# Two-layer adaLN attention and mixture of experts: when layer 1's row slots come free, and where its second tile list is made

### Which function is being tuned?

```python
# layer 1; mod, ga, gb from silu(c) @ wmod
h = _layernorm(x) * (1 + ca) + sa
x = x + ga * attention(h, W_qkv)
h = _layernorm(x) * (1 + cb) + sb
indices = argmax(softmax(h @ Wr + br))
out = 0
for i in range(8):
    xi = h * (indices == i)[..., None]
    out = out + (relu(xi @ W1[i] + b1[i]) @ W2[i] + b2[i])
x = x + gb * out
```

### What does the change do?

1. The load into row slot t % 8 waits until VectorE has finished the output of tile t - 8, and no longer until the scatter of that output has ended.
2. That scatter takes its token numbers from a new tile `to`, into which VectorE copies them, one column for each output tile, as it makes the output. VectorE still waits for the scatter of tile t - 8 before it writes output tile t and the column.
3. The last two parts of the second list (`route(1, 1, 6)`, `route(1, 1, 7)`), which VectorE did after the outputs of tiles 1 and 2, are done ahead of the output of tile 0.

```diff
         pad = sb("pad", [P, ROW1])
+        to = sb("to", [P, 8])
         yg = sb("yg", [P, RING, 2, D])
...
                     t = q * 4 + r
                     if t >= 8:
-                        sp.wait_ge(st[1][t % 8], 16 * (t // 8))
+                        sp.wait_ge(y_ready[1], BIAS + (t - 7))
                     sp.dma_start(xt1[:, t % 8, :], xs_d[1][bass.ds(at[r], P), :]).then_inc(ld[1][t % 8], 16)
                     load_w1(1, q, r, e[r], t < 4)
...
                 pool.wait_ge(y_ready[1], BIAS + t + 1)
                 g.indirect_dma_start(out=out.rearrange("b s d -> (b s) d"),
-                                     out_offset=bass.IndirectOffsetOnAxis(ap=xt1[:, t % 8, D:D + 1].bitcast(I32), axis=0),
+                                     out_offset=bass.IndirectOffsetOnAxis(ap=to[:, t % 8:t % 8 + 1].bitcast(I32), axis=0),
                                      in_=yt[1][:, t % 8, :], in_offset=None, bounds_check=NB * S - 1, oob_is_err=False).then_inc(st[1][t % 8], 16)
...
                 if t >= 8:
                     dve.wait_ge(st[1][t % 8], 16 * (t // 8))
                 y, x = yt[1][:, t % 8, :], xt1[:, t % 8, :]
+                v.tensor_copy(to[:, t % 8:t % 8 + 1], x[:, D:D + 1])
                 link(v.tensor_tensor(y, ps_o[:, r % 2, 0:D], tile(B2[1], e), ALU.add))
...
                     for part in (1, 2, 3):
                         route(1, 2, part)
-                    quad(1, 0, [lambda: (route(1, 2, 4), route(1, 2, 5)), lambda: route(1, 1, 6), lambda: route(1, 1, 7)])
+                    route(1, 1, 6)
+                    route(1, 1, 7)
+                    quad(1, 0, [lambda: (route(1, 2, 4), route(1, 2, 5))])
                     quad(1, 1, [lambda: route(1, 2, 6), lambda: None, lambda: route(1, 2, 7)])
```

### What did one profiled run look like?

The page is one execution under the profiler, slowest core; times in us unless marked ns, Lnnn a source line. Parts: engine busy times, 40 slices in busy tenths (PEclk is TensorE's granted clock), DMA queues, the critical chain, the costliest instruction groups (busy, mean ns, idle before and its releaser), DMA issues.

```text
span 559.9 us, 12915 instructions
## 1 busy us (share of the span) xinstructions
PE 465.8 (83%) x3333; PEld 398.4 (71%) x3334; DVE 333.5 (60%) x1266; ACT 319.0 (57%) x983; POOL 282.6 (50%) x334
## 2 busy tenths in 40 slices
PE   3899994987589889899999899999886487779992
PEld 1477773666488879899869756777665486678992
DVE  2676657588255661353135959999998857224441
ACT  1567773566376756566637577777555154346661
POOL 6254334466248376320554678775347256535442
PEclk9999998899699999999999999999999689779996
DMA  6099300111458686688957331221014677967760
GB/s 191 9 286 307 131 19 1 37 58 57 132 151 242 178 250 209 195 258 255 265 146 205 94 101 37 58 57 39 20 63 174 224 231 244 286 204 224 243 217 7
DMA packets 73518, 85.48 MB, mean 153 GB/s; under 512 B 8956, under 2 KB 51927, under 8 KB 73460
## 3 DMA queue, kind: packets, MB, share of 16 engines
q1 hardware_dynamic: 66036, 67.98, 41.2%
q0 software_dynamic: 7424, 16.81, 9.1%
HBM read 59.00 MB, written 22.08 MB: 145 GB/s over the span
## 4 chain that ended last, share of the span: by engine, by line
DVE 22%; PE 21%; DMA 7%; issue 5%; POOL 3%; SPq 1%; ACT 1%; POOLq 0%; DVEq 0%; ACTq 0%
PE ps_s L708 9%; PE ps_o L715 8%; DVE acc L1427 3%; DMA out_dram<-probT,xt 3%; DMA xt<-xs_scratch 2%; DVE negm L1395 2%; POOL xs_scratch L927 2%; DVE stats L1325 2%; PE ps_a L700 2%; PE ps_s L555 1%; DVE R L1407 1%; DMA prob<-xs_scratch 1%; DVE newton L1238 1%; DVE newton L1237 1%; DVE mv L1328 1%
## 5 line engine op out<-in xcount | busy, mean ns | idle before, releaser
L1146 ACT ACTIVATE V<-ps_s,b1T 128x128 f32<-128x128 f32 x448 | 128.2, 369 | 69.8 <-PE ps_s L708 69.0
L715 PE MATMUL ps_o<-W,V 128*128 x896 | 122.4, 281 | 10.4 <-ACT V L1146 6.8
L927 POOL DMA_INDIRECT xs_scratch<-R,slot x96 | 94.7, 986 | 67.0 <-DVE slot L1514 37.5
L708 PE MATMUL ps_s<-xT,W 128*128 128x128 f32 x896 | 126.2, 287 | 0.0
L715 PEld LDWEIGHTS ps_o<-W,V 128*128 128x128 f32 x896 | 111.8, 196 | 12.6 <-issue 12.2
L708 PEld LDWEIGHTS ps_s<-xT,W 128*128 128x128 f32 x896 | 115.8, 202 | 0.6
L938 POOL DMA_INDIRECT yg<-ys_scratch,yslot x64 | 62.8, 982 | 57.2 <-DMA ys_scratch<-yt 28.2
L611 PEld LDWEIGHTS ps_o<-V,probT 128*128 128x128 f32 x512 | 67.5, 194 | 29.1 <-issue 26.1
L1635 DVE TENSOR_TENSOR yt<-ps_o,B 128x128 f32<-128x128 f32 x72 | 20.7, 290 | 89.7 <-PE ps_o L715 64.7
L611 PE MATMUL ps_o<-V,probT 128*128 128x128 f32 x512 | 68.3, 277 | 1.6 <-ACT probT L1033 1.6
L593 PE MATMUL ps_s<-hT,gT 128*128 128x512 f32 x128 | 66.2, 604 | 0.8 <-ACT gT L1033 0.8
(11 more groups left out here) (237 smaller groups left out, 653.5 us busy)
## 6 DMA issues: line engine op xcount, KB each, us to landing
W<-in_L_ffn_W_dram SPq DMA_DIRECT2D x112, 256.0 KB
xt<-xs_scratch SPq DMA_DIRECT2D x40, 192.5 KB, 3.9
prob<-xs_scratch SPq DMA_DIRECT2D x72, 64.0 KB
ys_scratch<-yt SPq DMA_DIRECT2D x36, 128.0 KB
R<-Hc SPq DMA_DIRECT2D x16, 256.0 KB, 2.8
R<-in_L_attn_q_dram SPq DMA_DIRECT2D x8, 256.0 KB, 4.2
MB<-mod_scratch SPq DMA_DIRECT2D x4, 512.0 KB, 5.3
xs_scratch<-pad SPq DMA_DIRECT2D x1, 1540.0 KB, 10.6
```

Source lines behind the costliest of these rows:

```text
L708: last = mm(ps_s[:, r % 2, c * P:(c + 1) * P], W1[:, r, c * P:(c + 1) * P], xT[:, r % 2, :], start=True, stop=True)
L715: last = mm(ps_o[:, r % 2, 0:D], hTm[:, r % 2, c, :], W2[L][:, bass.ds(e, 1), c, :].rearrange("p a d -> p (a d)"), start=(c == 0), stop=(c ...
L927: g.indirect_dma_start(out=xs_d[L], out_offset=bass.IndirectOffsetOnAxis(ap=slot[L][:, COL[L][s] + c:COL[L][s] + c + 1], axis=0), in_=R[:, ...
L1146: last = fn(hTm[:, r % 2, c, :], ps_s[:, r % 2, c * P:(c + 1) * P], ACT.Gelu if L == 0 else ACT.Relu, bias=b1T[L][:, bass.ds(e * HC + c, 1)])
```

### How fast was the old version?

| | before |
|---|---|
| time, median of 3 runs | 562.12 us |
| lowest of the 3 | 558.18 us |
| profiled execution, own time | 561.7 us |
| profiled execution, span of the core | 559.9 us |
| mean granted TensorE clock | 0.953 |
| PE busy | 465.8 us (83%) |
| PEld busy | 398.4 us (71%) |
| DVE busy | 333.5 us (60%) |
| ACT busy | 319.0 us (57%) |
| POOL busy | 282.6 us (50%) |

### Faster or slower?

Run time went down by 1.4%.

| | before | changed kernel |
|---|---|---|
| median of runs | 561.98 us (558.18 to 562.12, and one run of 2580.46) | 553.29 us (552.19 to 555.11) |
| ratio to before, 95% interval | | 0.9856 (0.981 to 0.9902) |
| profiled execution: own time, span | 561.7, 559.9 us | 552.19, 550.4 us |
| mean granted TensorE clock | 0.953 | 0.957 |

The kernel became 8.7 us faster; by the ratio, which is taken over the fast runs alone and leaves the run of 2580.46 us out, that is 1.4%. Up to the expert tiles nothing moved: the four transposes of the last block, which I take as the zero of this stage, start at 442.06 us now.

A forecast was written before the change was run, and what follows sets the result against it. It took row loads waiting for output scatters to hold TensorE in layer 1's expert tiles: 15.6 idle + 4 clock - 6 left over - 0.3 = 13 us, so 562 becomes 549 us, 8 in 10 within 542 to 557.

The forecast's parts named there:

- the three waits for a scatter: Layer 1's expert tiles: row loads wait for output scatters, links of 6.42, 4.20 and 4.27 us; all three go.
- The copy is off the path: Expert tiles: the added copy, about 0.2 us per tile on VectorE, 45% busy at most, costs no time.
- The list ahead of the first tile: Second list's 4.9 us of VectorE work fills its 4.66 us wait; first tile's output some 0.3 us later.
- near 457: Tile 8's row load, issued at 463.70 us before, waits only for the second scatter and can go near 457.
- what is left over: Around the third list: 6 us of lost time stays and is subtracted from the gain.
- 15.6 us of TensorE's idle time in 450 to 550 us: TensorE is busy 84.4 us there; the 15.6 us idle counts as gain, less 6 us left over.
- a stand of 3 to 4 us before tile 16: Third list: pad stores and a row load outlast TensorE's 7 us of tiles, so it still stands 3 to 4 us.
- 2 us of slow clock: After the stand at the third list, a slower TensorE clock remains, worth 2 us.
- The slow clock of the kernel before: At 480 to 500 us a granted clock of 0.67 stretches TensorE's work; put at 4 us of gain.
- the 2.4 us to issue four pad stores: After tile 15's W load, four pad stores take 2.4 us to issue and 4.65 to land.
- The other side: Crowded traffic lands each load 1 to 2 us late, list paid in full (5 us): 565 us; slower by over 2% 0.04.

### Why was the prediction right in direction and too large in size?

The prediction put 549 us, with 542 to 557 as its range, and held a gain of over 2% for the likelier outcome. Measured: 553.29 us for 561.98, a gain of 1.4%.

**Main cause.** The slot of a tile's input rows had been held until the scatter of that tile's output had landed, and the row load of eight tiles later waited for it. With only that link cut (and the token numbers copied) the kernel took 555.54 us, ratio 0.9886 (0.9825 to 0.9946). With only the second tile list made earlier it took 558.96 us, ratio 0.9975 (0.9943 to 1.0007), an interval that still holds no gain at all. Both together have 0.9856, the product of the two. In the profiled executions, counted from the start of the last block's transposes (the zero of the stage), tile 12's row load is issued at 27.1 instead of 35.5 us, the third tile list starts at 44.6 instead of 50.0 us, and from that list to the end it takes 63.7 instead of 67.7 us.

**That the three waits for a scatter would go was right.** The chain of the kernel before held three output scatters ahead of a row load, 6.42, 4.20 and 4.27 us, and the changed kernel's holds none. Behind the third list TensorE stands no more until its last product (10.00 us busy in each 10 us from 490 to 530 us). That it was a wait and not the bytes of the weights, a run shows: with 1.5 MB fewer W1 bytes for tiles 8 to 15 the kernel before took 562.26 us, ratio 0.9998 (0.9953 to 1.0042).

**The copy is off the path, as said.** 40 copies of 0.153 us; VectorE stands 39.3 us ahead of them for TensorE:
```profile
L1642 DVE COPY to<-xt 128x1 f32<-128x1 f32 x40 | 6.1, 153 | 40.1 <-PE ps_o L716 39.3
```

**The list ahead of the first tile cost 0.3 us there, as said.** The prediction set 4.9 us of list against VectorE's wait of 4.66 us. The list took 4.45 us (447.70 to 452.15 us), and with the copy behind it the first output starts 10.70 instead of 10.39 us after the zero. But tile 8's load went at 460.04 us and not near 457. It waits for the scatter of the second set, whose last part GpSimd issues at 453.54 us, and SyncE waited 3.3 us for it. In the kernel with the smaller W1 loads the same scatter took 5.72 us to land; a load near 457 left it about 3 us less.

**The step that failed is what is left over.** The prediction took all 15.6 us of TensorE's idle time in 450 to 550 us as gone, but for a stand of 3 to 4 us before tile 16 and 2 us of slow clock, 6 us in all. With that it also had the stand before tile 12 gone, since the scatter ahead of it was. That stand did not go: 4.16 us before, 5.04 us now. Before tile 16 it is 3.81 us (3.12 before), as forecast, and behind the two come 3.3 us of slow clock. (That is five groups of x8 matmuls that the timeline shows at more than 1.25 us instead of 1.06.) So 12.2 us are left and not 6. In the sum of the prediction, 15.6 + 4 - 12.2 - 0.3 = 7.1 us come out instead of 13; measured 8.7. The slow clock of the kernel before, put at 4 us, was 5.1 by the same count, which takes the sum to 8.2. What did go are small stands: 5.6 us of them ahead of tile 12, now 0.6, and 2.6 us behind tile 16, now 0.5. Of the 5.6 us, 2.5 were TensorE waiting for VectorE's outputs between the parts of the list, and no scatter at all. One smaller reading was off too: the 2.4 us to issue four pad stores are those of the first four, at 471.23 us; the four behind tile 15's load took 2.89.

**Where the stand at tile 12 comes from.** With the slots free and the list early, SyncE issues the loads of tiles 8 to 11 and four pad stores on end, and tile 12's load after them, 8.4 us earlier than before. It takes 6.64 us to land, 3.25 before: 3.4 of the 8.4 us are given back while the load is on its way. The share of busy DMA engines does not tell the two apart (1.05 while this load was out, 0.91 before), and neither does their mean rate (255 and 246 GB/s). So about twice the bytes were moved while the load was out, 1.7 MB for 0.8, worked out from rate and time. With W1 loads a quarter as large the same load landed in 4.39 us, so the bytes ahead of it are shown for 2.2 of the 3.4 us. The pads are not needed for it: with all of them behind tile 15's load it still took 6.69 us. The rest was not taken apart. The Trainium skill, "DMA: Bandwidth & Descriptors", section "Queues, rings and completion order", says that each DMA engine takes turns between the queue rows that have work, a packet at a time. This fits a SyncE load that slows while GpSimd's scatters are out, and both queues had work in 460 to 492 us (66.1% and 23.0% of the engines' time), but no run here parts the two.

**Why removing that stand gains nothing.** The third list needs the pads and the scatter of the third set, and both wait for tiles. The last W1 load ahead of the pads waits for tile 11's first product, which stands behind tile 12's transpose in TensorE's order; GpSimd's second half of the scatter waits for tile 7's output. So a late load at tile 8 or 12 delays the third list too, and an early one only moves the stand (list and end in us of the stage, from one profiled execution each; time is the median):

| | stand before tile 8 or 12 | stand before tile 16 | third list starts | from there to the end | time |
|---|---|---|---|---|---|
| changed kernel | 5.04 | 3.81 | 44.6 | 63.7 | 553.29 |
| all pads ahead of tile 8's load | 6.05 | 2.94 | 44.6 | 63.6 | 554.53 |
| all pads after tile 15's load | 1.14 | 9.29 | 45.3 | 63.9 | 555.85 |
| W1 loads of tiles 8 to 15 cut to a quarter | 2.83 | 5.36 | 42.6 | 64.6 | 552.79 |

My first explanation of what was left was that four pads stand ahead of tile 12's load in SyncE's order. The order does place the stand, as rows two and three show, but it was changed both ways and the time did not fall. From the third list to the end it takes 63.6 to 64.6 us in all four, so what counts is when that list can start. Row four has it 2.0 us earlier, and its time is 0.5 us lower, which is within the noise. Whether an earlier second half of GpSimd's scatter, with the pads early, would move the list was not tried.

**The other side** that the prediction named (each load 1 to 2 us later and the list paid in full, 565 us) did not come, but its first half did happen in one place: the load of tile 12 landed 3.4 us slower.

### What carries over to other kernels?

Free an input buffer when its last reader is done, not when the result's store is: copy out the few bytes that the store still needs. Before counting a removed wait in full, add up what the engines behind it will then issue together; an earlier issue may be paid back in landing time (here 8.4 us earlier, 3.4 us slower). And where a later barrier (here the third list) sets the pace, count a gain ahead of it by how much earlier the barrier opens, and not by the stand that disappears: with the pads moved, a stand of 5.04 us shrank to 1.14 and the kernel took 555.85 us, no less than 553.29.

### What was not expected of the hardware?

The landing time of one 192.5 KB row load ran from 2.30 us in the kernel before (tile 16's, after several slices of 0.2 us without any DMA traffic) to 6.64 and 7.43 us in the crowd of loads, pads and scatters, in the same stage of nearly the same kernel. In the stretch from 460 to 492 us of the changed kernel, in 40 slices, the busy share of the DMA engines in tenths (9 is 90% or more) and what they moved:
```profile
DMA  2599999999999999998999999999973202488899
GB/s 82 158 263 349 376 324 277 310 345 396 386 400 333 200 148 167 206 286 288 382 394 411 414 387 375 373 390 372 319 179 88 82 0 82 50 258 307 299 325 343
```
The Trainium skill, "DMA: Bandwidth & Descriptors", section "Where 436 GB/s comes from", has 435 GB/s as the ceiling of the ports and about 358 as a core's part of the HBM. The trace, with one core at work, stays under the first and is above the second in 13 slices of 0.8 us, at up to 414 GB/s. From 470.4 to 473.6 us, while tile 12's load was out, four slices moved 148 to 206 GB/s at the same share of 90% or more, so a busy engine and a full rate are two things. Why the rate fell there was not taken apart.
